# Preparing a sorted graph: ranking in four buffers, compaction on two planes, strided fields written by ScalarE

**Profiler page.** One profiled execution on the slowest core, in us unless ns is written; L12 is line 12 of the kernel. 1 busy time (PEld: TensorE's weight loads), 2 busy tenths in 40 slices (PEclk: granted clock), 3 DMA queues, 4 the chain that ended last, 5 costly groups with the idle time before them and its releaser, 6 DMA issues. The chain is left out here.

```text
span 3767.4 us, 92998 instructions
## 1 busy us (share of the span) xinstructions
PE 2934.9 (78%) x19557; PEld 1885.7 (50%) x19557; DVE 3300.9 (88%) x13396; ACT 2387.4 (63%) x5746; POOL 2186.0 (58%) x2359
## 2 busy tenths in 40 slices
PE   0144426888788788888888499999999999999998
PEld 0011105666666666666666255555555555555554
DVE  8844428999999999999999599999999999999998
ACT  0000007999899999989999266666666666666665
POOL 0166644555455445545554377777777777777774
PEclk9966658999999999999999699999999999999999
DMA  1000006776666666766766377777777777777775
GB/s 51 0 1 1 1 9 94 130 130 135 121 133 132 124 128 130 133 124 128 135 130 128 89 188 181 180 184 182 180 180 186 180 179 187 180 180 185 180 180 140
DMA packets 626188, 493.56 MB, mean 131 GB/s; under 512 B 330800, under 2 KB 599600, under 8 KB 625680
## 3 DMA queue, kind: packets, MB, share of 16 engines
q1 hardware_dynamic: 568016, 386.66, 41.2%
q0 software_dynamic: 57792, 102.97, 17.0%
HBM read 331.99 MB, written 157.29 MB: 130 GB/s over the span
## 5 line engine op out<-in xcount | busy, mean ns | idle before, releaser
L2543 POOL DMA_INDIRECT s_rows<-h_dram,s_idx x1044 | 992.3, 950 | 292.6 <-issue 244.4
L2135 POOL TENSOR_TENSOR m_q_rows<-m_x1s,m_h1s 128x384 f32<-128x384 f32 x261 | 260.6, 998 | 608.3 <-ACT m_h1s L2193 550.4
L2663 PE MATMUL sp_g<-s_wb,s_hT 128*128 128x512 f16 x2349 | 609.2, 379 | 0.0
L2676 PE MATMUL sp_g<-s_proj,s_onehot 128*128 128x384 f16 x3132 | 594.1, 326 | 0.0
L2127 POOL DMA_INDIRECT m_xg<-in_x_dram,m_idx x522 | 497.7, 954 | 155.8 <-issue 106.5
L2579 ACT ACTIVATE s_proj<-sp_p,s_share 128x384 f16<-128x384 f32 (+1 forms) x522 | 297.9, 571 | 229.6 <-PE sp_p L2651 228.8
L2651 PE MATMUL sp_p<-s_wq,s_dT 128*128 128x384 f16 x1566 | 344.7, 329 | 93.9 <-DVE s_proj L2787 92.8
L719 POOL DMA_INDIRECT lists_src<-p_ent,p_pos x240 | 233.6, 973 | 274.9 <-issue 212.3
L2676 PEld LDWEIGHTS sp_g<-s_proj,s_onehot 128*128 128x128 f16 x3132 | 306.3, 98 | 172.0
L2169 ACT ACT_TABLE_LOAD x1 | 1.3, 1283 | 577.7 <-PE mp_k L2215 577.7
L2590 ACT ACTIVATE s_ru<-sp_g,s_unscale 128x768 f32<-128x768 f32 x261 | 235.0, 900 | 190.1 <-PE sp_g L2676 190.1
(11 more groups left out here) (270 smaller groups left out, 7886.0 us busy)
## 6 DMA issues: line engine op xcount, KB each, us to landing
m_x<-in_x_dram SPq DMA_DIRECT2D x261, 192.0 KB
h_dram<-m_h1s SPq DMA_DIRECT2D x261, 192.0 KB
q_dram<-m_q_rows SPq DMA_DIRECT2D x261, 192.0 KB
s_h_rows<-h_dram SPq DMA_DIRECT2D x261, 192.0 KB
s_q_rows<-q_dram SPq DMA_DIRECT2D x261, 192.0 KB, 4.7
out_dram<-s_out_rows SPq DMA_DIRECT2D x261, 192.0 KB
s_erow<-lists_dst SPq DMA_DIRECT2D x261, 128.0 KB
s_erow<-lists_src SPq DMA_DIRECT2D x261, 128.0 KB
```

Of the source, the lines that this page charges most:

```text
L2135: G_.tensor_tensor(q_rows[:, st.slot(4), :], x1s[:, st.slot(4), :], h1s[:, st.slot(4), :], ALU.add).then_inc(S["q"], 1)
L2543: G_.indirect_dma_start(out=rows[:, s4, q, :], out_offset=None, in_=h1_dram[0:G * GROUP, :], in_offset=bass.IndirectOffsetOnAxis(ap=idx[:, ...
L2663: T.matmul(bank[:, t, :], hT[:, st.slot(4), of, t * P:(t + 1) * P], wb[:, w, :], start=(q == 0), stop=False, skip_group_check=True)
L2676: mm = T.matmul(ps_g[s2][:, t, 0:H3], onehot[:, st.slot(4), k, t * P:(t + 1) * P], proj[:, s2, k, w, :], start=False, stop=(k == 1 and w = ...
```

**Old kernel.**

| | us |
|---|---|
| median of three runs (3769.52 to 6292.41) | 3772.24 |
| the profiled execution | 3769.3 |
| its span, first to last instruction | 3767.4 |
| preparation, to the last row transfer | about 543 |
| of it the ranking loop, first to last scatter | 367 |

**Computes.**

```python
h = jnp.maximum(_layernorm(x), 0.0)
x = x + _L0_gnn_ref(h, edge_index, W1, b1, W2, b2)      # MLP per edge, segment_max by destination
h = jnp.maximum(_layernorm(x), 0.0)
x = x + _L1_gnn_ref(h, src, dst, W_in, b_in, ...)       # segment means in both directions, then a GRU cell
```

**Patch.** It has three parts, all in `prepare_sorted`; the scatters stay the same in number and content.

- The ranking trip still has 16 columns, but in four buffers (`RING`) of four columns (`PART`), each with its own scatter semaphore. DVE's order in a trip is now: `columns(0)`, two columns ranked, `columns(1)`, two more, `positions(0)`, two more, `columns(2)`, and so on. POOL waits once per buffer.
- The distance no longer has its own plane. It is shifted left by 17 bits (`KEY_BITS`) and packed into the source's plane; the mask tests the shifted bit, and zeroing a moved edge clears source and distance together. Afterwards the source is masked out again.
- DVE writes the fields 2 to 6 as dense tiles (`high_i`, `low_i`, `loc_1`, `last`, `past`), and five copies on ACT bring them into the 16-byte records. SP's edge transfer waits for all five.

```diff
-        planes = [sb(f"planes{q}", [P, 3, COLS], I32) for q in range(2)]
+        planes = [sb(f"planes{q}", [P, 2, COLS], I32) for q in range(2)]
-            sp.wait_ge(s_edges, 1)
+            sp.wait_ge(s_edges, 5)
...
             with pool.Fori(0, trips) as i:
-                for h in range(2):
-                    pool.wait_ge(s_pos, 2 * i + h + 1)
+                for h in range(RING):
+                    pool.wait_ge(s_pos, RING * i + h + 1)
                     pool.sem_inc(s_go, 1)
                     for k in range(2):
-                        for u in range(U // 2):
+                        for u in range(PART // 2):
                             G_.indirect_dma_start(
...
+        @block.scalar
+        def _(act):
+            edge16 = edge[:, :, :].bitcast(F16)
+            act.wait_ge(s_blank, 1)
+            for q, (field, tile) in enumerate(((2, high_i), (3, low_i), (4, loc_1), (5, last), (6, past))):
+                act.wait_ge(s_field, q + 1)
+                A.copy(edge16[:, :, field], tile[:, :]).then_inc(s_edges, 1)
...
-            halves_of(cur[:, 0, :], edge16[:, :, 2], edge16[:, :, 3])
-            link(V.tensor_scalar(edge16[:, :, 4], loc[:, :], 1.0, None, ALU.add))
+            V.tensor_scalar(high_i[:, :], cur[:, 0, :], 8, None, ALU.arith_shift_right).then_inc(s_field, 1)
+            V.tensor_scalar(low_i[:, :], cur[:, 0, :], 255, None, ALU.bitwise_and).then_inc(s_field, 1)
+            V.tensor_scalar(loc_1[:, :], loc[:, :], 1.0, None, ALU.add).then_inc(s_field, 1)
             link(V.tensor_tensor(viol[:, :], near[:, 1, :], df[:, :], ALU.not_equal))
             link(V.tensor_tensor(viol[:, :], viol[:, :], out_f[:, :], ALU.mult))
-            link(V.scalar_tensor_tensor(out=edge16[:, :, 5], in0=loc[:, :], scalar=1.0, in1=viol[:, :], op0=ALU.add, op1=ALU.mult))
+            v.wait_ge(s_field, 3)
+            V.tensor_tensor(last[:, :], loc_1[:, :], viol[:, :], ALU.mult).then_inc(s_field, 1)
+            v.wait_ge(s_field, 4)
             link(V.tensor_tensor(viol[:, :], near[:, 2, :], df[:, :], ALU.not_equal))
-            V.tensor_tensor(edge16[:, :, 6], viol[:, :], out_f[:, :], ALU.mult).then_inc(s_edges, 1)
+            V.tensor_tensor(past[:, :], viol[:, :], out_f[:, :], ALU.mult).then_inc(s_field, 1)
...
+            v.wait_ge(s_field, 5)
+            link(V.tensor_scalar(shift_i[:, :], shift_i[:, :], KEY_BITS, None, ALU.logical_shift_left))
+            link(V.tensor_scalar(cur[:, 0, :], cur[:, 0, :], (1 << KEY_BITS) - 1, None, ALU.bitwise_and))
+            link(V.tensor_tensor(cur[:, 0, :], cur[:, 0, :], shift_i[:, :], ALU.bitwise_or))
             while bit < COLS:
-                sent(V.tensor_scalar(mask[:, :], cur[:, 2, :], bit, None, ALU.bitwise_and))
+                sent(V.tensor_scalar(mask[:, :], cur[:, 0, :], bit << KEY_BITS, None, ALU.bitwise_and))
                 link(V.tensor_copy(new[:, :, :], cur[:, :, :]))
-                sent(V.copy_predicated(new[:, 2, :], mask[:, :], zero_c[:, :]))
-                for q in (0, 1, 2):
-                    if q == 2:
-                        v.wait_ge(s_v, done[0] - 2)
-                    sent(V.copy_predicated(new[:, q, 0:COLS - bit], mask[:, bit:COLS], cur[:, q, bit:COLS]))
+                sent(V.copy_predicated(new[:, 0, :], mask[:, :], zero_c[:, :]))
+                sent(V.copy_predicated(new[:, 1, 0:COLS - bit], mask[:, bit:COLS], cur[:, 1, bit:COLS]))
+                v.wait_ge(s_v, done[0] - 1)
+                sent(V.copy_predicated(new[:, 0, 0:COLS - bit], mask[:, bit:COLS], cur[:, 0, bit:COLS]))
                 v.wait_ge(s_v, done[0])
...
-            link(V.tensor_copy(sf[:, :], cur[:, 0, :]))
+            link(V.tensor_scalar(part_i[:, :], cur[:, 0, :], (1 << KEY_BITS) - 1, None, ALU.bitwise_and))
+            link(V.tensor_copy(sf[:, :], part_i[:, :]))
...
                 def columns(h):
-                    v.wait_ge(s_scat[h], i * (HALF * 16))
+                    v.wait_ge(s_scat[h], i * (PART * 16))
...
                 def positions(h):
-                    v.wait_ge(s_read, i * N + (h + 1) * HALF)
+                    v.wait_ge(s_read, i * N + (h + 1) * PART)
...
-                    if q == HALF - 3:
-                        columns(1)
+                    if q % PART == PART - 3 and q < N - PART:
+                        columns(q // PART + 1)
                     if q < N - 2:
                         onehot(q + 2, i)
-                    if q % HALF == HALF - 1:
-                        positions(q // HALF)
+                    if q % PART == PART - 1:
+                        positions(q // PART)
```

More of the change, by code:

```diff
@@ L576, in prepare_sorted @@
     GP = G + G % 2
-    HALF = U
-    MAX_TRIPS = COLS // (2 * HALF)
+    PART = U // 2
+    RING = 4
+    MAX_TRIPS = COLS // (RING * PART)
     APART = 65536.0
     FAR = 1.0e6
+    KEY_BITS = int(n_nodes).bit_length()
+    assert KEY_BITS + int(COLS).bit_length() <= 31
     SPAN = 4
@@ L593, in sem @@
             return mine[-1]
-        planes = [sb(f"planes{q}", [P, 3, COLS], I32) for q in range(2)]
+        planes = [sb(f"planes{q}", [P, 2, COLS], I32) for q in range(2)]
+        shift_i = sb("shift_i", [P, COLS], I32)
+        high_i = sb("high_i", [P, COLS], I32)
+        low_i = sb("low_i", [P, COLS], I32)
+        loc_1 = sb("loc_1", [P, COLS])
+        last = sb("last", [P, COLS])
+        past = sb("past", [P, COLS])
         near_i = sb("near_i", [P, 3, COLS], I32)
@@ L639, in prepare_sorted @@
         prod = sb("prod", [P, 4, G])
[L640 to L645, removed]
+        kb = sb("kb", [P, RING, 2, PART // 2])
+        pb = sb("pb", [P, RING, 2, PART // 2])
+        rk = sb("rk", [P, RING, 2, PART // 2])
+        full = sb("full", [P, RING, 2, PART // 2])
+        pos = sb("pos", [P, RING, 2, PART // 2], I32)
+        ent = sb("ent", [P, RING, 2, PART // 2, 4], F16)
         zero_b = sb("zero_b", [P, P], BF16)
@@ L654, in prepare_sorted @@
         s_zero, s_oh, s_rank, s_read, s_last, s_pos, s_chain = (sem(q) for q in ("sums_cleared", "onehot", "ranks", "read", "sums_final", "positions", "columns"))
-        s_scat = [sem(f"scattered{h}") for h in range(2)]
+        s_field, s_blank = sem("fields"), sem("records_blank")
+        s_scat = [sem(f"scattered{h}") for h in range(RING)]
         s_out, s_go, s_filled, s_rows = sem("edges_out"), sem("go"), sem("lists_filled"), sem("rows_ready")
@@ L674, in _ @@
             trips = sp.value_load(kept_i[0:1, 1:2], min_val=1, max_val=MAX_TRIPS)
-            for h in range(2):
-                sp.wait_ge(s_scat[h], trips * (HALF * 16))
+            for h in range(RING):
+                sp.wait_ge(s_scat[h], trips * (PART * 16))
                 sp.sem_inc(s_go, 1)
@@ L726, in _ @@
             T = nc.tensor
-            N = 2 * HALF
+            N = RING * PART
             pe.wait_ge(s_const, 15)
@@ L865, in _ @@
             v.wait_ge(s_kmax, 1)
-            link(V.tensor_scalar(kept_i[:, 0:1], kept[:, 1:2], float(2 * HALF - 1), None, ALU.add))
+            link(V.tensor_scalar(kept_i[:, 0:1], kept[:, 1:2], float(RING * PART - 1), None, ALU.add))
             link(V.tensor_scalar(kept_i[:, 3:4], kept_i[:, 0:1], 4, None, ALU.arith_shift_right))
             V.tensor_scalar(kept_i[:, 1:2], kept_i[:, 3:4], 1.0, None, ALU.max).then_inc(s_trips, 1)
-            link(V.tensor_copy(sf[:, :], cur[:, 0, :]))
+            link(V.tensor_scalar(part_i[:, :], cur[:, 0, :], (1 << KEY_BITS) - 1, None, ALU.bitwise_and))
+            link(V.tensor_copy(sf[:, :], part_i[:, :]))
             groups_of(sf[:, :])
@@ L897, in columns @@
                 def columns(h):
-                    c0 = i * (2 * HALF) + h * HALF
-                    v.wait_ge(s_scat[h], i * (HALF * 16))
[L900 to L903, removed]
+                    c0 = i * N + h * PART
+                    v.wait_ge(s_scat[h], i * (PART * 16))
+                    V.tensor_copy(kb[:, h, :, :], quot[:, bass.ds(c0, PART)].rearrange("p (u k) -> p k u", k=2)).then_inc(s_chain, 1)
+                    V.tensor_copy(pb[:, h, :, :], place[:, bass.ds(c0, PART)].rearrange("p (u k) -> p k u", k=2)).then_inc(s_chain, 1)
+                    V.tensor_copy(ent[:, h, :, :, :], entries[:, bass.ds(c0, PART), :].rearrange("p (u k) e -> p k u e", k=2)).then_inc(s_chain, 1)
+                    v.wait_ge(s_chain, i * (5 * RING) + (5 * h + 1 if h else 3))
                 def positions(h):
-                    v.wait_ge(s_read, i * N + (h + 1) * HALF)
+                    v.wait_ge(s_read, i * N + (h + 1) * PART)
                     V.tensor_scalar(full[:, h, :, :], rk[:, h, :, :], float(P - 1) - 0.5, float(1 << 20), ALU.is_gt, ALU.mult).then_inc(s_chain, 1)
                     V.tensor_tensor(pb[:, h, :, :], pb[:, h, :, :], rk[:, h, :, :], ALU.add).then_inc(s_chain, 1)
-                    v.wait_ge(s_chain, i * 10 + 2 * h + 8)
+                    v.wait_ge(s_chain, i * (5 * RING) + (5 * h + 8 if h < RING - 1 else 5 * RING))
```

11 lines of the change are left out of this document (6 added, 5 removed).

**Outcome.** The edit saved 2.6% of the run time.

The changed kernel takes 3674.97 us (median of four runs, 3671.24 to 3678.39), against 3772.24 us for the kernel before in the comparison (median of three, 3769.52 to 3774.54; the one run at 6292.41 in the table above was disturbed and is left out). The ratio is 0.9742, with a 95% interval of 0.973 to 0.9755: 2.6% faster. The profiled run took 3675.56 us, its span 3673.5; the kernel before had 3769.3 and 3767.4. The span fell by 93.9 us.

The account below looks back on a forecast made before the run. POOL standing still for positions at 14 trip changes was taken to bound the ranking loop. Savings of 59.2 (loop), 13.0 (fields) and 12.4 us (planes) sum to 84.6, giving a forecast of 3686 us, range 3674 to 3712.

Parts of the forecast that it names:

- What bounds the loop: Ranking loop: DVE's wait for buffer 1 precedes buffer 0's positions, so POOL loses 4.12 us in each of 14 trip changes.
- the margin: Ranking loop with four buffers: DVE needs 5.6 us, POOL needs positions after 11.5, leaving 5.9 us to spare.
- The loop's term: Ranking loop: 57.7 us saved at trip changes, 2.5 at the first scatter, less 1 for the jump: 59.2 us.
- The two hiccups stay: Ranking loop: two pauses of POOL, 4.0 us in all, were expected to remain after the change.
- Jump back: POOL's return to the ranking loop's head: bounds 0 to 49 us over 14 trips, 1 us taken.
- rival A: POOL's jump back shows in full at 14 trip changes: up to 3.5 us each, time 3734 us; chance 0.08.
- First scatter: Ranking loop's start: positions come after four columns, not eight, so 2.9 us earlier at most, 2.5 taken.
- Fields: Preparation: dense field writes on DVE, with strided copies on ACT off the path, save 13.0 us.
- Planes: Compaction: ten passes on two planes instead of three save 12.4 us after the added instructions.
- B: Each of 240 scatters held by a DVE instruction of 0.42 us: 101 us more, time 3787 us; chance 0.04.
- C: DVE does not keep ahead at trip changes: 1.5 us of every wait remains, 21 us, time 3707; chance 0.06.
- Rival D: The unedited long stages after preparation move: 10 us allowed either way; no separate chance given.

**Why the prediction was right, and where its terms were off.**

The forecast of 3686 us lies 11 us above the median; faster by over 2% had the most of the chance. The range from 3674 us held the median of 3674.97 by 1 us only, and the same kernel measured again gave 3672.86 and 3670.04, below it: the mechanism was right, but that the range held is in part luck. What the sum lacked is in the loop with its first scatter (5.0 us) and in the long stages (4.9). By its steps:

- **What bounds the loop: right, and shown.** The wait for the buffer issued last, ahead of the next positions, is the cause: moving that wait alone, with two buffers, takes the loop from 367.96 to 308.15 us, and putting it back in smaller buffers makes it 412. The trip change of 5.40 us (5.47 with the buffers undone) is 1.27 now; the margin forecast as 5.9 us is 213.87 - 206.81 - 0.9 = 6.2 by the timeline.
- **The loop's term: 57.7 forecast for the trip changes, 57.3 of it there; the hiccups wrong.** "The two hiccups stay" was the step that failed: with four buffers no gap of that kind is left in the loop, and the 4.0 us came on top. They stand in front of the 114th and the 226th scatter in all six profiles with two buffers (2.3 us of idle in place of 0.30, and 1.65 where the wait is moved) and in none of the eight with four. They lie 112 scatters apart with trips of sixteen and with trips of eight, so the length of a trip doesn't set them; the cause was not found. Pauses of the same kind stand elsewhere, with four buffers too: in the second layer POOL stands still for about 2 us at every 104th gather, before and after the change alike; whether their cause is the same, no run shows. Two of these in the changed kernel:

```profile
2206.68 0.94 POOL L2569 DMA_INDIRECT s_rows<-h_dram,s_idx  x1 [2.02 <-issue]
...
2366.74 0.94 POOL L2569 DMA_INDIRECT s_rows<-h_dram,s_idx  x1 [1.94 <-issue]
```

- **Jump back: 1 us allowed, nothing measured.** All gaps of the changed loop are 0.30 us, so the bound below held and rival A is out. The Trainium skill (Runtime: NRT & Kernel Launch, section Instruction fetch mechanics) describes a stall at a taken branch whose target lies outside the fetched window; the 14 jumps of this loop show no stall, and whether their target lies outside, no run shows.
- **First scatter: 2.5 forecast, 2.87 measured.** The upper bound of 2.9 was the better value.
- **Fields: 13.0 forecast, 13.5 measured, 13.3 by undoing it.** DVE's records take eight dense instructions now. The timeline of DVE, ACT and SP, to be held against the earlier trace rows:

```profile
40.39 0.68 DVE L846 TENSOR_SCALAR p_high_i<-p_planes 128x992 int32<-128x992 int32 x1
42.44 4.60 ACT L741 CAST p_edge<-p_high_i 128x992 f16<-128x992 int32 x1
47.05 1.19 DVE L855 TENSOR_TENSOR p_past<-p_viol,p_out_f 128x992 f32<-128x992 f32 x1
48.16 1.18 DVE L857 SCALAR_TENSOR_TENSOR p_over<-p_flag,p_quot 128x992 f32<-128x992 f32 x1
...
59.75 4.92 ACT L741 CAST p_edge<-p_past 128x992 f16<-128x992 f32 x1
64.70 0.34 SPq L682 DMA_DIRECT2D edges_dram<-p_edge  x1
```

  From the first field to L857 that is 48.16 - 40.39 = 7.77 us, where before it was 60.70 - 39.66 = 21.04: 13.3. The size that was off is ACT's: 4.60 to 4.92 us per copy, near the dear bound of 4.55 and not near the 1.1 extended from ACT's dense rows. It cost nothing, as the cover was there: the edge transfer starts at 64.70 in place of 61.11, and the trip count behind it on SP is due only after the compaction.
- **Planes: 12.4 forecast, 12.0 measured, 11.7 by undoing it.** One pass, from mask to mask, takes 72.78 - 67.40 = 5.38 us in place of 7.03, with no gap in front of the last predicated copy:

```profile
67.40 0.68 DVE L881 TENSOR_SCALAR p_mask<-p_planes 128x992 int32<-128x992 int32 x1
68.00 1.19 DVE L882 COPY p_planes<-p_planes 128x1984 int32<-128x1984 int32 x1
69.22 1.26 DVE L883 COPY_PREDICATED p_planes<-p_mask,p_zero_c 128x992 int32<-128x992 int32 x1
70.37 1.24 DVE L884 COPY_PREDICATED p_planes<-p_mask,p_planes 128x991 int32<-128x991 int32 x1
71.50 1.24 DVE L886 COPY_PREDICATED p_planes<-p_mask,p_planes 128x991 int32<-128x991 int32 x1
72.78 0.68 DVE L881 TENSOR_SCALAR p_mask<-p_planes 128x992 int32<-128x992 int32 x1
```

- **Rivals B and C.** Scatters held by DVE do not occur in this kernel, but the rival was dismissed for a reason that was too general: flat durations beside the ranking instructions said nothing of other kinds, such as the dense copy (0.2 us per meeting) and the two-input instruction (0.84 once). C is out: no gap longer than the ordinary 0.3 is left that waits for positions.
- **Rival D, the long stages.** They gave 4.9 us in the profiled pair, within the 10 allowed. With the 5.0 by which the loop and its first scatter beat their 59.2, and 0.7 less than forecast from fields and planes by the table, this makes up the 9.3 us by which the span fell more than 84.6.

**What to carry to other kernels.**

Where an engine waits for a buffer to come free, look at what stands behind that wait on the same engine and who needs it: doing first the step that the other engine needs gave 59.8 of the 62.5 us that more buffers gave, and smaller buffers alone made it worse, as the same stall came twice as often. A wait that stays long in the profile is harmless once the engine that sets the pace no longer stands behind it, so read the idle time of that engine and not the wait. Where a strided write can't be avoided, move it to an engine with nothing to do, and price it by the strided rows, not by the dense ones.

**What the runs showed of the hardware.**

- A dense DVE copy of 128x992 floats (0.67 us) and an indirect scatter of POOL (0.97 us) hold each other up: the scatter takes up to 1.355 us (0.2 more on average), or the copy up to 0.957. A scatter held up from inside ends 0.12 us after the copy. A two-input instruction of 1.19 us stood beside a scatter of 1.81 us once. Accumulating instructions of 1.25 us leave the scatters at 0.97, and the ranking instructions of 0.1 to 0.4 us at 971/972 ns (min, median).
- ACT writing 992 half-precision values 16 bytes apart takes 4.60 to 4.92 us, a little longer than DVE's dearest strided write (4.55) and twice its casts (2.36).
- POOL's loop over its trips costs no time at the jump back: 0.30 us between the last scatter of one trip and the first of the next.
